# Expert stage of a fused embedding, state-space and mixture-of-experts kernel: index columns of their own for the gathers, tile owners worked out before the masks

**Trace summary.** How to read it: one execution, slowest core, us unless ns; L and a number is a source line. 1 busy time by engine, 2 the same in 40 slices (tenths; PEclk the granted TensorE clock), 3 DMA queues, 4 the chain that set the end, 5 groups by cost and what they waited for, 6 DMA issues and landing times. The chain is left out here.

```text
span 1732.5 us, 23265 instructions
## 1 busy us (share of the span) xinstructions
PE 1453.3 (84%) x6746; PEld 967.1 (56%) x6747; DVE 1333.4 (77%) x1536; ACT 833.2 (48%) x1871; POOL 1077.8 (62%) x634
## 2 busy tenths in 40 slices
PE   6787796989789788968888896988681899999997
PEld 4444453545445444534544453544351889999996
DVE  4599999999999999999999999999977122222222
ACT  2565656666575665666565556666530111111111
POOL 2476786887787688768676886767841233434343
PEclk9898998999899899989899897999885999999999
DMA  3413214141322314041313313132204767767772
GB/s 94 165 47 128 98 58 147 36 146 47 135 78 83 116 70 147 28 152 47 110 65 116 134 33 129 53 128 76 85 3 139 263 197 202 223 201 223 201 223 57
DMA packets 67203, 202.78 MB, mean 117 GB/s; under 512 B 17838, under 2 KB 29852, under 8 KB 67132
## 3 DMA queue, kind: packets, MB, share of 16 engines
q1 hardware_dynamic: 54410, 184.89, 30.6%
q0 software_dynamic: 12144, 16.13, 4.9%
q10 hardware_dynamic: 578, 0.99, 0.1%
HBM read 189.95 MB, written 12.03 MB: 117 GB/s over the span
## 5 line engine op out<-in xcount | busy, mean ns | idle before, releaser
L651 POOL TENSOR_TENSOR ring<-dtu,brep 128x1536 f32<-128x1536 f32 x191 | 657.5, 3447 | 265.4 <-DVE states L670 168.4
L682 PE MATMUL py<-ring,ident 128*128 128x384 f32 x1536 | 600.7, 540 | 130.7 <-ACT yg L695 110.2
L670 DVE TENSOR_TENSOR_SCAN states<-states,ring 128x768 f32<-128x768 f32 x384 | 673.6, 1754 | 19.2 <-ACT states L636 8.5
L682 PEld LDWEIGHTS py<-ring,ident 128*128 128x128 f32 x1536 | 312.8, 211 | 391.0 <-issue 140.4
L636 ACT ACTIVATE states<-dt_,aneg 128x376 f32<-128x376 f32 x768 | 406.3, 560 | 0.1
L672 DVE TENSOR_TENSOR ring<-states,crep 128x768 f32<-128x768 f32 x384 | 367.6, 957 | 13.2
L633 ACT ACTIVATE states<-zero_cols 128x16 f32<-128x16 f32 x384 | 70.6, 184 | 407.9 <-DVE ring L672 404.9
L1490 DVE COPY yidx<-place 128x1 int32 (+1 forms) x56 | 8.5, 154 | 250.9 <-DMA out_tokens<-ys,yidx 250.8
L1424 POOL DMA_INDIRECT xs<-x_scratch,yidx x56 | 55.5, 991 | 221.8 <-DVE yweight L1496 192.3
L1467 ACT ACTIVATE act_g<-gate 128x768 f32<-128x768 f32 x55 | 44.6, 811 | 307.1 <-PE up L1461 307.1
L471 PE MATMUL pf<-xT,wxz 97*128 97x384 f32 (+1 forms) x384 | 150.0, 530 | 26.9 <-ACT zs L486 25.9
(11 more groups left out here) (235 smaller groups left out, 1711.2 us busy)
## 6 DMA issues: line engine op xcount, KB each, us to landing
brep<-b_c_rows SPq DMA_DIRECT2D x64, 768.0 KB, 4.1
crep<-b_c_rows SPq DMA_DIRECT2D x64, 768.0 KB, 5.9
w<-in_w SPq DMA_DIRECT2D x55, 768.0 KB, 4.4
rest<-in_w_rest SPq DMA_DIRECT2D x55, 384.0 KB, 4.8
wd<-in_wd SPq DMA_DIRECT2D x8, 576.0 KB, 7.2
ptok<-in_p_tok SPq DMA_DIRECT2D x8, 384.0 KB, 6.9
pT<-in_p_T SPq DMA_DIRECT2D x7, 384.0 KB, 7.1
out_tokens<-h SPq DMA_DIRECT2D x8, 288.0 KB, 2.2
```

What stands on the lines that cost most here:

```text
L651: gp.tensor_tensor(ring[:, w % NRING], dtu[:, d, o, :].unsqueeze(1).to_broadcast([128, GN, T]), brep[:, ng], ALU.mult).then_inc(dbu_ok, 1)
L670: v.tensor_tensor_scan(h_in, h_in, x_in, 0.0, ALU.mult, ALU.add).then_inc(scan_ok, 1)
L682: mm = pe.matmul(py[:, 0:T], ident[:], ring[:, w % NRING, i, :], start=(ng == 0 and i == 0), stop=False)
```

**Timings so far.**

| what | value |
| --- | --- |
| time, median of 3 runs | 1731.7 us |
| lowest, highest | 1730.59, 1732.05 us |
| the profiled execution's own time | 1734.24 us |
| its span | 1732.5 us |
| busy in the span: TensorE, VectorE, ScalarE, GpSimd | 84%, 77%, 48%, 62% |
| mean granted TensorE clock | 0.92 of full speed |
| routing begins, about | 1311 us |
| first gather issued | 1340.62 us |

**Reference program.**

```python
logits = (xf @ router_w.T).astype(jnp.float32)
top_logits, top_idx = jax.lax.top_k(logits, K)
top_w = jax.nn.softmax(top_logits, axis=-1).astype(x.dtype)
out = jnp.zeros_like(xf)
for e in range(E):
    w_e = jnp.sum(top_w * (top_idx == e), axis=-1)
    h = jax.nn.silu(xf @ Wg[e].T) * (xf @ Wu[e].T)
    out = out + h @ Wd[e].T * w_e[:, None]
```

**Patch.** Gathers read their row numbers from a new ring `gidx`, whose column VectorE fills with no wait on a scatter; scatters keep `yidx`, filled by VectorE just before the scaling of the tile's rows and announced by a semaphore of its own, which GpSimd waits for. The three operations that make `owner` stand right behind `ends`, in front of the masks. SyncE loads the gate and up weights of tiles 1 to 3 as soon as the owners are known, in front of the down weights of experts 3 to 5, and no longer waits for the first gathers before tiles 2 and 3. TensorE drops its wait for the owners before the first transposes.

```diff
+        gidx = sb("gidx", [128, 4], I32)
         yidx = sb("yidx", [128, 4], I32)
...
-        ix_ok = sem("row_places_ready")
+        ix_ok = sem("gather_places_ready")
+        yx_ok = sem("scatter_places_ready")
...
-            gp.indirect_dma_start(xs[:, b, :], None, dram["x3"], bass.IndirectOffsetOnAxis(ap=yidx[:, r:r + 1], axis=0)).then_inc(xs_in[b], 16)
+            gp.indirect_dma_start(xs[:, b, :], None, dram["x3"], bass.IndirectOffsetOnAxis(ap=gidx[:, r:r + 1], axis=0)).then_inc(xs_in[b], 16)
...
-        def dve_y(v, j, b, n):
+        def dve_y(v, j, b, n, r):
+            v.tensor_copy(yidx[:, r:r + 1], place[:, bass.ds(j, 1)]).then_inc(yx_ok, 1)
+            wait(v, y_out[b], 16 * n)
             v.wait_ge(y_ps, j + 1)
-            wait(v, y_out[b], 16 * n)
             v.wait_ge(wt_ok, j + 1)
             v.tensor_scalar(ys[:, b, :], yps[:, 0:D], yweight[:, b:b + 1], None, ALU.mult).then_inc(y_sb, 1)

-        def dve_idx(v, j, b, n, r):
-
-            wait(v, y_out[b], 16 * (n - 1))
-            v.tensor_copy(yidx[:, r:r + 1], place[:, bass.ds(j, 1)]).then_inc(ix_ok, 1)
+        def dve_idx(v, j, r):
+            v.tensor_copy(gidx[:, r:r + 1], place[:, bass.ds(j, 1)]).then_inc(ix_ok, 1)
...
             gp.wait_ge(y_sb, j + 1)
             alone(gp)
-
+            gp.wait_ge(yx_ok, j + 1)
+            if not isinstance(j, int):
+                alone(gp)
             wait(gp, y_out[1 - b], 16 * (n + b))
...
             turn(v, v.tensor_tensor_scan(ends[:], one8[:], tiles_f[:], 0.0, ALU.mult, ALU.add), "ends")
+            turn(v, v.tensor_tensor(le[:], ...), "ge")
+            turn(v, v.tensor_reduce(owner_f[:], le[0:1], AX.X, ALU.add), "sum")
+            turn(v, v.tensor_scalar(owner[:], owner_f[:], float(E - 1), None, ALU.min), "owner")
             turn(v, v.tensor_tensor(starts[:], ends[:], tiles_f[:], ALU.subtract), "starts")
...
-            turn(v, v.tensor_tensor(le[:], ...), "ge")
-            turn(v, v.tensor_reduce(owner_f[:], le[0:1], AX.X, ALU.add), "sum")
-            turn(v, v.tensor_scalar(owner[:], owner_f[:], float(E - 1), None, ALU.min), "owner")
-
             v.wait_ge(rt_t, 1)
...
-            dve_idx(v, 0, 0, 0, 0)
-            dve_idx(v, 1, 1, 0, 1)
+            dve_idx(v, 0, 0)
+            dve_idx(v, 1, 1)
...
             sp.dma_start(dram["x3"][0:NTOK, XR:XW].rearrange("(p t) e -> p t e", t=NTT), row_w[:]).then_inc(weights_out, 16)
+            sp.wait_ge(rv.sem, rv.after("owner", 0))
+            for j in range(1, NW):
+                sp_tile(sp, j, j)
             for e in range(3, HEAD):
                 down_weights(e)
-            sp.wait_ge(rv.sem, rv.after("owner", 0))
-            sp_tile(sp, 1, 1)
             for b in range(2):
                 sp.wait_ge(xs_in[b], 16)
-            for j in range(2, NW):
-                sp_tile(sp, j, j)
             for e in range(HEAD, E):
                 down_weights(e)
...
             def tile(j, b, n, r):
-                dve_idx(v, j + 2, b, n + 1, (r + 2) % 4)
-                turned(j, b, n)
+                dve_idx(v, j + 2, (r + 2) % 4)
+                turned(j, b, n, r)
...
-            pe.wait_ge(rv.sem, rv.after("owner", 0))
             pe_xT(pe, 0, 0, 1)
```

More of the change, by code:

```diff
@@ L1513, in build_experts @@
         rv = Steps(sem("routing_dve"), "max0 eq0 cand0 best0 pick0 left max1 eq1 cand1 best1 pick1 both diff "
-                   "den w0 w1 totals cum tiles0 tiles1 tiles2 ends starts excl off map s slots slot in_tile at_row in_tile_f at_row_f "
-                   "tile0 id0 row0 tile1 id1 row1 ge sum owner empty above token place began of_tile")
+                   "den w0 w1 totals cum tiles0 tiles1 tiles2 ends ge sum owner starts excl off map s slots slot in_tile at_row in_tile_f at_row_f "
+                   "tile0 id0 row0 tile1 id1 row1 empty above token place began of_tile")
         MIDDLE = float(NTOK // 2)
@@ L1574, in dve_route @@
             turn(v, v.tensor_tensor_scan(ends[:], one8[:], tiles_f[:], 0.0, ALU.mult, ALU.add), "ends")
+            turn(v, v.tensor_tensor(le[:], tile_f[:].unsqueeze(2).to_broadcast([128, NJ, E]), ends[:].unsqueeze(1).to_broadcast([128, NJ, E]), ALU.is_ge), "ge")
+            turn(v, v.tensor_reduce(owner_f[:], le[0:1], AX.X, ALU.add), "sum")
+            turn(v, v.tensor_scalar(owner[:], owner_f[:], float(E - 1), None, ALU.min), "owner")
             turn(v, v.tensor_tensor(starts[:], ends[:], tiles_f[:], ALU.subtract), "starts")
@@ L1591, in dve_route @@
                 turn(v, v.tensor_tensor(is_row[:, k], col[:].unsqueeze(1).to_broadcast([128, NTT, 128]), at_row_f[:, k].unsqueeze(2).to_broadcast([128, NTT, 128]), ALU.is_equal), f"row{k}")
-            turn(v, v.tensor_tensor(le[:], tile_f[:].unsqueeze(2).to_broadcast([128, NJ, E]), ends[:].unsqueeze(1).to_broadcast([128, NJ, E]), ALU.is_ge), "ge")
-            turn(v, v.tensor_reduce(owner_f[:], le[0:1], AX.X, ALU.add), "sum")
-            turn(v, v.tensor_scalar(owner[:], owner_f[:], float(E - 1), None, ALU.min), "owner")
             v.wait_ge(rt_t, 1)
@@ L1700, in _, with turned @@
             dve_route(v)
-            def turned(j, b, n):
+            def turned(j, b, n, r):
                 dve_weight(v, j, b, n)
@@ L1705, in turned @@
                 if not isinstance(j, int) or j > 0:
-                    dve_y(v, j - 1, 1 - b, n - 1 + b)
+                    dve_y(v, j - 1, 1 - b, n - 1 + b, (r - 1) % 4)
             def tile(j, b, n, r):
-                dve_idx(v, j + 2, b, n + 1, (r + 2) % 4)
-                turned(j, b, n)
+                dve_idx(v, j + 2, (r + 2) % 4)
+                turned(j, b, n, r)
             def last(j, b, n, r):
-                turned(j, b, n)
-                dve_y(v, j, b, n)
+                turned(j, b, n, r)
+                dve_y(v, j, b, n, r)
             all_tiles(v, tile, last)
```

**Outcome.** Run time stayed within half a per cent, down by 0.37%.

| | before | changed |
| --- | --- | --- |
| median of 6 runs | 1730.74 us | 1723.12 us |
| lowest, highest | 1725.71, 1732.05 us | 1720.33, 1723.88 us |
| profiled execution: its own time, its span | 1734.24, 1732.5 us | 1721.63, 1719.9 us |

The ratio of the times, changed to before, is 0.9963, with a 95% interval of 0.9952 to 0.9974: about 6.4 us less, and 4.5 to 8.3 us by the interval. The two medians as they stand differ by 7.6 us, which lies inside that interval. The change made the kernel faster by 0.37%.

What follows compares the result with a forecast made beforehand. The prediction took TensorE's 6.54 us a tile as the bound once a scatter-to-gather loop at 6.76 us was untied. Its terms, -9.4 us for the loop and +1.4 us for the head, sum to -8.0 us: 1723.7 us, range 1720.0 to 1728.2.

Steps and rivals of the forecast that it cites:

- main mechanism: Expert tiles: separate gather columns take the scatter out of the gather's loop, freeing up to 11.7 us of TensorE's time.
- Scatters in a row: Expert tiles: scatters still follow one another, but at about 3.6 us for each landing they fit into 6.54 us.
- the loop's term: Expert tiles, 53 steps: gathers leave TensorE's path; 9.4 us less taken, out of at most 11.7 us.
- The head: Before the first gather: owner operations moved ahead of the masks delay row places and first gather, 1.4 us more.
- beginning tiles 1 to 3 early brings nothing by itself: Head: early weight loads of tiles 1 to 3 gain nothing, since the gather arrives last.
- The prediction's rival: First gathers and later tiles: early weights and overlapping scatters slow gathers, head adds 4 us, 1736 us; slower given 0.06.

**Why the prediction was right.**

The prediction was 1723.7 us in a range of 1720.0 to 1728.2; the median is 1723.12 us. Direction, main mechanism and total hold. Two of its terms missed.

**The main cause: VectorE's wait for a scatter in front of each gather's index column.** The prediction said that a tile needs 6.54 us of TensorE and got 6.76, that the rest was lost in a loop from a scatter's landing over the index copy to the next gather, and that columns of their own take the scatter out of it. Runs confirm this. With the columns alone the kernel took 1723.56 us (ratio to the kernel before 0.9960, 0.9946 to 0.9974). With the changed kernel and this one wait put back it took 1729.47 us (0.9993, 0.9982 to 1.0005). Between the first and the last transposes lie 353 us in the traces of all three kernels without the wait (352.9, 353.2, 353.3) and 362.2 to 364.7 us in the three with it. The wait itself was long, 196.4 us over 41 tiles on VectorE, and most of that cost nothing, since VectorE is idle there anyway. What cost was only that the loop took longer to come round than TensorE's 6.54 us.

**Where the loop lost it.** The prediction counted 0.22 us a tile in the mean. The trace of the kernel before has two parts. From the tenth tile to the 54th the loop took 6.68 us, and TensorE lost about 0.15 us a tile, 6.4 us in all. There a round is the scatter's landing (3.5 to 3.8 us), VectorE's index copy and row weight, the issue of the gather, and the issue of the next scatter behind it; the gather's own landing is not in it. The other 5.2 us lie in the eight steps from the second tile to the tenth, four of which took 7.44 to 8.41 us: there the chain goes through three gathers that took 5.06, 6.34 and 5.36 us to land. The changed kernel, which issues its gathers earlier, is free of both. Why those three gathers took so long, no run shows.

**Scatters in a row would still fit.** Right: in the changed kernel GpSimd stands idle for 3.6 to 3.7 us ahead of each scatter, until its rows are there.

**The size of the loop's term.** Predicted was 9.4 us of at most 11.7; the trace gave 11.6 us. The prediction held something back because TensorE's recorded waits on gathers in the bulk were short, and for early tiles that share the transfers with weights. The waits there were short because the bulk lost only about 0.15 us a tile. There was nothing to hold back: with a gather issued well ahead, early tiles run at 6.54 us like all others from the third on, with the weights loaded early or late. The early tiles were where nearly half of the gain lay.

**The head.** Predicted was a loss of 1.4 us: owners in front of the masks delay the row places, and "beginning tiles 1 to 3 early brings nothing by itself, since the gather arrives last". The first half was right (predicted was a gather 1.3 to 1.4 us later, and the first gather is issued 1.43 us later after `ends`). The second half is the step that failed: the prediction put the early load of tile 1 at nothing. Because the gather arrives last, whatever runs beside it counts, and before it was tile 1's weights, asked for at 1339.57 us, one microsecond ahead of the gather. Moved away, they let the first transposes follow the gather after 3.2 us in place of 5.0, and the head came out 0.4 us shorter. Four kernels with tile 1's load well ahead of the gather show 3.2 to 3.3 us, among them one that loads tiles 2 and 3 as late as before; the two with tile 1's load beside the gather show 4.7 and 5.0 us. A load can only start once its owner is known, so the four also work out the owners early, and no run moved the load alone. The stretches of 13 and 10 us around it (busy us of PE, PEld, DVE, ACT and POOL, then granted clock, share of the transfer engines, GB/s) show the traffic moved. Before:

```profile
1324.00:1337.00 13.00, 1.30 (x24) 1.16 (x24) 12.79 (x7) 0.00 (x0) 0.00 (x0) 0.50 0.30 121
1337.00:1347.00 10.00, 2.16 (x27) 1.68 (x28) 4.21 (x15) 0.67 (x2) 2.30 (x2) 0.50 0.44 145
```

Changed:

```profile
1324.00:1337.00 13.00, 1.30 (x24) 1.16 (x24) 12.72 (x9) 0.00 (x0) 0.00 (x0) 0.50 0.98 381
1337.00:1347.00 10.00, 3.52 (x33) 3.01 (x34) 3.32 (x12) 1.67 (x2) 3.25 (x3) 0.50 0.21 55
```

The transfers now run at 381 GB/s while VectorE makes masks, and stand at 55 GB/s when the gathers come. The Trainium skill, DMA: Bandwidth & Descriptors, Issuing engines are not separate DMA queues, says that transfers started by different engines run on the same 16 DMA engines and interleave. The traces agree: with a load from SyncE beside it, a gather from GpSimd came 1.4 to 1.8 us later. The prediction's rival, at 1736 us, was that early weights would still be under way at the first gathers, and that gathers and scatters would slow each other. Neither came: the first gather landed in 3.15 us, and the medians of the stage are 2.8 us for a gather and 3.5 us for a scatter.

The head as a whole is worth nothing that can be timed: early owners, early loads and TensorE's dropped wait, without the new columns, measured 1730.30 us, ratio 1.0002 (0.9993 to 1.0012).

**What stays open.** The two traces differ by 12.6 us, the timed medians by 7.6. About 1.0 us of the 12.6 is spread ahead of the change. The traced execution of the kernel before was also a long one (1734.24 us against a median of 1730.74, and none of its 20 timed runs is above 1734.26), that of the changed kernel a short one (1721.63 against 1723.12). From the second transposes to the last, the three kernels without the wait take 345.58 us in each trace, and the three with it 8.9, 10.5 and 11.6 us more. The 8.9 us are from the kernel that has the changed head without the new columns, whose traced execution lay near its median (1730.67 against 1730.30 us), the 11.6 us from the long execution before. So about 9 us may be nearer to the usual loss than 11.6, but with one trace of each kernel this is not shown. Timed runs of the kernel before scatter more too, 1725.9 to 1734.3 us over 20 runs against 1722.8 to 1724.1 over 5 of the kernel with the columns alone. So the total of 8.0 us came close to the timed 7.6 partly by luck: against the traces its loop term was 2.2 us too small and its head term 1.8 us too large, and the traces in turn show more than the timed runs.

**What to carry to other kernels.**

When two loops run almost level, the long wait in the table is not the loss: take the period of the chain in the bulk, subtract the period where one engine alone carries it, and multiply by the tiles; here about 0.15 us of a 4.8 us wait was real. Then look at the steps one by one, since a mean hides the long ones: four early steps held nearly half of this loss. An index or a descriptor column shared by a load and a store ties the next load to an old store; a copy of its own costs VectorE 0.15 us a tile and unties them. In a head where one small transfer arrives last, ask what else is transferred beside it, and move that ahead of it into a stretch where the transfer engines have room; here this gave back 1.8 us, and the early owners that it needed cost 1.4 us.

**What the hardware showed.**

The same indirect gather of 128 rows landed in a median of 2.8 us when it was issued behind a scatter-add, and in 3.8 to 4.2 us when the scatter-add was issued 1.3 to 1.4 us behind it; the scatter-add took a median of 3.5 to 3.6 us in both. The order of the two on GpSimd seems to matter for the gather's landing, but no run changed the order alone. The Trainium skill, DMA: Bandwidth & Descriptors, Anatomy of one DMA, puts the fixed cost of such a transfer at about 2 us, most of it the receipt of the last write. The least landing here, 2.7 us from issue, is in keeping with it.

TensorE's steps in the changed kernel are very even: all 52 steps from the third transposes on are 6.53 or 6.54 us, at a granted clock of 1.0 (the 2.4 GHz level) from 1400 to 1690 us, while 209 to 223 GB/s of weights, gathers and scatters pass in the 50 us stretches from 1400 to 1650 us.
